# A softplus in an eight-sequence transformer kernel: the bound of 30 moves from ahead of the exponential to the logarithm

**Trace summary.** The page is one execution under the profiler, slowest core; times in us unless marked ns, Lnnn a source line. Parts: engine busy times, 40 slices in busy tenths (PEclk is TensorE's granted clock), DMA queues, the critical chain, the costliest instruction groups (busy, mean ns, idle before and its releaser), DMA issues. The chain is left out here.

```text
span 1011.1 us, 13064 instructions
## 1 busy us (share of the span) xinstructions
PE 791.6 (78%) x3904; PEld 544.1 (54%) x3904; DVE 600.1 (59%) x1495; ACT 567.6 (56%) x1002; POOL 489.3 (48%) x436
## 2 busy tenths in 40 slices
PE   7799997588888878998999847657574778777577
PEld 4588886344454445666776635435443444444255
DVE  6622333558877871223334497769755788787655
ACT  5744445544554206445544529957674888788533
POOL 1411202336543674124334756637774777457750
PEclk9899999799999978999989767977797999998789
DMA  9940000000000000000000524565656575643124
GB/s 345 425 115 1 0 1 1 1 1 1 0 1 1 0 1 1 1 0 1 1 1 29 182 63 135 193 176 166 211 194 195 177 223 156 194 129 102 50 77 126
DMA packets 75920, 92.89 MB, mean 92 GB/s; under 512 B 24032, under 2 KB 61920, under 8 KB 73808
## 3 DMA queue, kind: packets, MB, share of 16 engines
q1 hardware_dynamic: 65248, 65.87, 20.5%
q0 software_dynamic: 10464, 25.66, 8.0%
q10 hardware_dynamic: 144, 0.59, 0.2%
HBM read 45.95 MB, written 46.13 MB: 91 GB/s over the span
## 5 line engine op out<-in xcount | busy, mean ns | idle before, releaser
L2061 PE MATMUL PS<-TEMP,KEEP 128*128 x320 | 120.4, 520 | 34.3 <-ACT TEMP L1570 33.2
L767 POOL DMA_INDIRECT KEEP<-moved,small x96 | 106.2, 1107 | 74.6 <-issue 48.5
L672 POOL DMA_INDIRECT slots<-KEEP,small x96 | 100.4, 1045 | 46.3 <-issue 26.2
L1570 ACT ACTIVATE TEMP<-PS 128x512 f32<-128x512 f32 (+2 forms) x92 | 51.6, 562 | 92.1 <-DVE TEMP L1179 91.5
L2061 PEld LDWEIGHTS PS<-TEMP,KEEP 128*128 128x128 f32 x320 | 68.3, 229 | 63.3 <-issue 48.9
L1516 ACT ACTIVATE KEEP<-PS,TEMP 128x512 f32<-128x512 f32 x96 | 64.2, 690 | 55.4 <-PE PS L1947 54.2
L618 POOL TENSOR_TENSOR KEEP<-KEEP 128x1024 f32<-128x1024 f32 x32 | 63.8, 2007 | 53.4 <-PE PS L1865 51.6
L1947 PE MATMUL PS<-TEMP_R 128*128 128x512 f32 x288 | 77.7, 427 | 9.8 <-POOL TEMP_R L712 9.0
L2083 PE MATMUL PS<-KEEP,TEMP 128*64 128x128 f32 x480 | 39.1, 302 | 52.1 <-issue 20.9
L1947 PEld LDWEIGHTS PS<-TEMP_R 128*128 128x128 f32 x288 | 57.8, 203 | 26.9 <-POOL TEMP_R L712 9.9
L1865 PE MATMUL PS<-KEEP,TEMP 128*128 128x512 f32 x128 | 62.5, 616 | 9.5 <-DVE TEMP L958 8.2
(11 more groups left out here) (277 smaller groups left out, 1912.5 us busy)
## 6 DMA issues: line engine op xcount, KB each, us to landing
slots<-LX SPq DMA_DIRECT2D x14, 1024.0 KB, 25.3
moved<-LX SPq DMA_DIRECT2D x20, 512.0 KB, 3.6
TEMP<-slots SPq DMA_DIRECT2D x20, 512.0 KB, 4.1
TEMP<-experts SPq DMA_DIRECT2D x80, 64.5 KB
TEMP<-seconds SPq DMA_DIRECT2D x1, 3072.0 KB, 11.4
TEMP<-early SPq DMA_DIRECT2D x1, 2765.0 KB, 12.1
TEMP<-experts SPq DMA_DIRECT2D x80, 32.5 KB
TEMP<-slots SPq DMA_DIRECT2D x10, 258.0 KB, 3.6
```

The costliest lines, as they stand in the source:

```text
L672: pool.indirect_dma_start(dst, bass.IndirectOffsetOnAxis(ap=pos[:, h, 2 * m + k:2 * m + k + 1], axis=0), src, None).then_inc(SC[h], 16)
L767: pool.indirect_dma_start(G[:, n % 4, k, 0:w], None, src, bass.IndirectOffsetOnAxis(ap=pos[:, h, 2 * m + k:2 * m + k + 1], axis=0))\
L1570: act.activation(TG[:, g % 4, q_tiles(g, u), o:o + z - a], q_part(g, u, a, z), ACT.Tanh, scale=0.5)\
L2061: last = pe.matmul(o, hT[:, e % 3, P * j:P * (j + 1)], EW2[:, 384 * (j % 2):][:, bass.ds(at[j], n)], start=True, stop=True)
```

**Starting point.**

- median of 3 runs: 1012.21 us (1008.33 to 1015.1)
- the profiled execution: 1012.9 us, its span 1011.1 us
- instructions: 13064
- mean granted PE clock, share of full speed: 0.912

**Reference program.**

```
def _inl(ctrl, xs, vs, mu):
    a, b, g = jnp.split(ctrl, 3, axis=-1)
    v_next = sigmoid(a) * vs - softplus(b) * (xs - mu)
    x_next = xs + 0.1 * sigmoid(g) * v_next
    return (x_next, v_next)
```

**Change tried.**

`top_b`, its calls and its semaphore v_ab go. The exponential waits for the copies (v_b) and reads BC, two groups at once, in place of AB; it writes AB as before. It also waits for v_el, that is for the end of `moved_on` of the pair that had this AB before. The larger of the two becomes max(min(ln(1 + e^b), 30), b), a scalar_tensor_tensor in place of a tensor_tensor.

```diff
@@ SEMAPHORES
-p_t p_h p_q a_x a_g a_t a_l v_b v_ab v_c v_el v_up
+p_t p_h p_q a_x a_g a_t a_l v_b v_c v_el v_up
@@ DVE
-            def top_b(g):
-                dve.wait_ge(S["v_b"], UNIT_AT[g + 1])
-                b = BC[:, g % 4].rearrange("p j d -> p (j d)")
-                dve.tensor_scalar(AB[g // 2 % 2][:, g % 2], b, SOFT_TOP, None, ALU.min).then_inc(S["v_ab"], 1)
-
@@ elements
-                dve.tensor_tensor(b, b, soft, ALU.max).then_inc(S["v_c"], 1)
+                dve.scalar_tensor_tensor(b, soft, SOFT_TOP, b, ALU.min, ALU.max).then_inc(S["v_c"], 1)
@@ DVE, order of the steps
-            top_b(0)
             weights(0)
             for s in range(1, NG + 2):
...
                 if s < NG:
                     if unit_count(s) == 2:
                         copy_b(s, 1)
-                    top_b(s)
                 if s >= 2:
                     moved_on(s - 2)
@@ ACT
             def soft(b):
                 act.preload_act_table_set("natural_log_exp_and_others")
-                act.wait_ge(S["v_ab"], 2 * b + 2)
-                act.activation(AB[b % 2], AB[b % 2], ACT.Exp).then_inc(S["a_l"], 1)
+                act.wait_ge(S["v_b"], UNIT_AT[2 * b + 2])
+                need(act, S["v_el"], 2 * b - 2)
+                raw = BC[:, 2 * (b % 2):2 * (b % 2) + 2].rearrange("p g j d -> p g (j d)")
+                act.activation(AB[b % 2], raw, ACT.Exp).then_inc(S["a_l"], 1)
                 act.wait_ge(S["a_l"], 2 * b + 1)
                 act.activation(AB[b % 2], AB[b % 2], ACT.Ln, bias=1.0).then_inc(S["a_l"], 1)
                 act.preload_act_table_set("gelu_and_others")
```

**Forecast.** No engine is full: DVE's order, POOL's indirect DMAs and ACT, PE and DVE together bound successive stretches. Gains of 1.5 + 2.2 = 3.7 us from 1012.9 gave 1009.2, as a median 1008.5; range 1003.5 to 1013.0 us.

**Outcome.**

| | runs | median us | lowest to highest |
|---|---|---|---|
| before | 16 | 1008.86 | 1005.26 to 1017.27 |
| after | 16 | 1003.05 | 998.08 to 1013.82 |

The account below looks back on a forecast made before the run.

Parts of the forecast that it names:

- The level: Whole kernel before the change: median 1012.21 us, with the profiled execution of 1012.9 us taken as 0.7 above it.
- First stretch: 580 to 607 us: two clamps delay the sort and thus POOL, 1.07 and 0.45 us, together 1.5 us gained.
- 607 to 771: Stretch in us where POOL's 96 indirect DMAs set the length: gain 0, on either bound.
- POOL gets quicker: Rival, three POOL-bound stretches: 150 indirect DMAs each 0.09 us shorter, 14 us more gained, thus 995 us; chance 0.06.
- 771 to 906: Stretch in us of nine softplus rounds, where POOL is waited for by nobody: together 2.2 us gained, bounds 0 and 4.1.
- four rounds of 0.45: Softplus at 785.76, 865.83, 883.25 and 898.08 us: DVE alone is at the end, 0.45 us gained each, together 1.8.
- the two of 0.19: Rounds at 800.22 and 813.86 us: ACT waits for DVE with PE close behind, 0.19 us gained each, together 0.4.
- the three of 0: Rounds at 827.51, 841.00 and 853.94 us: the copy already waits for PE, gain 0.
- The fused maximum and ACT's wait: L1219 as scalar_tensor_tensor and the exponential waiting for the copies: each taken to change the time by 0.
- Nothing comes through: Rival: the contended stretch gives nothing and PE is late in every round, time 1012 us; chance 0.17.
- DVE's order is the bound throughout: Rival, whole softplus part: all 56 removed instructions give 0.45 us each, 25 us, so 987 us; chance 0.03.
- The fused max is dearer: Rival at L1219: the fused instruction takes up to twice the time, 10.0 us slower in all, 1022 us; chance 0.04.

Follow-up runs that it names:

- the 52 clamps: Two clamps, one behind the other, put into each of steps 4 to 29 of the changed kernel, 52 extra DVE instructions: 1005.06 us, ratio 0.9968.

**Why the prediction was right and wrong.**

**The level, the step that failed.** "As a median I give 1008.5" took 1012.21 as the kernel's level, from three runs that lay between 1008.33 and 1015.1. Sixteen runs put it at 1008.86, two sets of 35 at 1007.74 and 1008.23, 23 at 1008.31. So the base was some 3.4 to 4.5 us too high, as much as the whole gain, and the range, which went down 5 us from the forecast for the bounds of the terms, had no room for it: moved down by 3.35, it would have been 1000.2 to 1009.7 and held the 1003.05. The profiled execution, against which I made the sum (1012.9 us), had 4.56 us from a low granted clock in its first stretch alone. I had set its 0.7 us above the median as if that were all that was to be said on it.

**The sum of the gain held within what the runs can tell, with one term set too firmly.** 3.7 us, ratio 0.9963; measured 0.9944 (0.9918 to 0.9971), 5.8 us between the medians, and again 0.9962 (0.9931 to 0.9992). By its terms:

- *First stretch, 1.5 us.* 1.58 us by five profiles at a clock of 0.91 up to the copy. The size was right, the reason only in part: I had a clamp of 1.07 us beside POOL and one of 0.45. In fact a clamp there also decides what else falls beside POOL's work; with that work out of the way the two were worth 0.91. The 6.1 us between the first two profiles would have been a wrong reading of the change.
- *607 to 771, nothing "on either bound".* This is the second step that I would not repeat. The stretch from the first L681 to the first gather of phase 1 is on record in more profiles than the two I started from. With no clamps in steps 4 to 29 it took 161.33, 164.76, 163.14 (the kernel with two clamps in even steps 30 to 48, whose first pair falls into its end), 162.46 and 163.16 us, a mean of 163.0; with clamps in odd steps 161.71; with clamps in even steps or in all 166.40, 164.17 and 165.37, a mean of 165.3; with two in each step 166.87. POOL's 96 indirect DMAs in it were busy 101.3 to 103.6 us in the five and 103.9 to 105.8 in the three. So some 2 us (an estimate from eight profiles, whose clocks were not matched, with a scatter of 3.4 within one kernel) may have come through here after all, and on POOL's own instructions, as the rival "POOL gets quicker" had it, but at 0.03 us each in place of 0.09. They would make up what the sum lacks, 3.6 against 5.8. Against it stand the two kernels with POOL's work moved, 173.38 us with all clamps and 173.51 with none. So the term is not shown to be nothing, and not shown to be 2 either. The prediction also counted 14 pairs here, where the profile has 13 softplus, and passed over 16.57 us in which POOL waits between its last L681 and its first gather, for the store of phase 0's last group; that gap was 15.7 to 17.5 us in all kernels without POOL's work moved, with no order by clamps.
- *771 to 906, 2.2 us.* 2.0 us, in rounds at equal clock or of a length that didn't follow it. The four rounds of 0.45 gave 0.47, 0.46, 0.46 and, in the last, 0.34 (from the softplus to the first L690, 7.77 us before, 7.43 in the second profile); the two of 0.19 gave 0.15 each; the three of 0 gave 0. In the last POOL's own gather has become the later one, in both profiles of the changed kernel: the first L690 has the 0.30 us of a plain issue ahead of it (894.50 above), where it had waited for DVE before.
- *Afterwards, nothing.* 105.2 and 105.3 us.
- *Ahead of the softplus, nothing.* The last sum stood 2.9 us earlier in the first pair (559.19 and 556.25). Over all profiles it stood between 553.2 and 561.0 us, both ends in kernels with clamps, so this is scatter.
- *The fused maximum and ACT's wait, nothing.* 687 and 685 ns; 0.5 us idle in both.

**The rivals.** "Nothing comes through" is out, since both intervals of the changed kernel lie below 1. "DVE's order is the bound throughout", 987, is out by the time and by the 52 clamps. "POOL gets quicker" asked for a mean below 1.02 us; it is 1.06, and of its 14 us at most some 2 are left. Of the Trainium skill's sentence ("GPSIMD Engine Reference", section "Key points") the half on two SBUF inputs agrees with the first stretch, where two-input instructions took 1.75 us beside POOL's. The half on a two-port mode isn't refuted: beside the same work the clamp, with one input, took 1.04 to 1.32 us in place of 0.43. Whether the clamp runs in such a mode no run here shows. "The fused max is dearer" is out by 687 ns.

What stays open: between the ratios of 0.9944 and 0.9962, and of 0.996 with clamps in steps 0 to 3, lies less than the intervals are wide. How much of the 5.8 us between the first medians is more than 3.6 can't be told from the runs. Which clock an execution gets in the stretch up to 580 us was not steered by any of these kernels. Over whole executions the mean granted clock was 0.9157 in 93 runs of the kernel before and 0.9174 in 28 of the changed one. Within either kernel the runs were some 5.5 us shorter for 0.01 more, so 0.9 us of the gain could be the clock's (an estimate), and whether the edit has a part in that isn't shown.

**What to carry to other kernels.**

A median of three runs of a kernel that scatters by 1% is itself a term of the sum: give it its own error, and add it to the range when the effect is smaller than that. Before an instruction on a full path is priced, ask for each step who is second; here the same 0.45 us were worth 0.46, 0.15 or nothing, and every second one was free. Before two profiles are subtracted, set the granted clock of each stretch beside it; a difference that a second profile of the same kernel takes back belongs to neither version. And when many variants have been profiled, read one stretch in all of them: each one that leaves the stretch alone is one more sample of its scatter.

**What I had not expected of the hardware.**

- **POOL's tensor_tensor beside DVE.** While POOL's L656 and L658 run, DVE's scalar_tensor_tensor of 128x512 takes 1.75 instead of 0.68 us and four of 128x128 take 4.22 instead of 1.14. The clamp, with one input, is held up too: 1.32 instead of 0.43. Tiny ones suffer most for their size, as L1212, two of 128x4, in the changed kernel's step 3, against its step 2:

```profile
575.01 0.23 DVE L1212 SCALAR_TENSOR_TENSOR small<-TEMP,small 128x4 f32<-128x4 f32 x2
...
587.86 1.30 DVE L1212 SCALAR_TENSOR_TENSOR small<-TEMP,small 128x4 f32<-128x4 f32 x2
```

- **The reverse.** POOL's indirect DMA instructions, 0.97 us when alone, are held up when they start during a DVE instruction of two SBUF inputs. In the twelve profiles, from 600 us on, 463 of them met nothing on DVE and took 0.97 us on average, none over 1.00. The 1186 that started in such an instruction of 128x512 took 1.22, and 180 that started in a copy from PSUM 0.97. In the profile of before one that started at 941.53 took 1.25 us and ended 0.84 after the L1219 it had started in, and one took 2.71 us beside three such instructions in a row. Timelines of POOL and of DVE, before:

```profile
796.25 2.71 POOL L672 DMA_INDIRECT slots<-KEEP,small  x1 [0.30 <-issue]
...
796.15 0.68 DVE L1219 TENSOR_TENSOR TEMP<-TEMP,LX 128x512 f32<-128x512 f32 x1
796.75 0.68 DVE L1221 SCALAR_TENSOR_TENSOR TEMP<-TEMP,KEEP 128x512 f32<-128x512 f32 x1
797.36 0.68 DVE L1226 TENSOR_TENSOR TEMP<-TEMP,KEEP 128x512 f32<-128x512 f32 x1
```

  It ended at 798.96, 0.92 us after the last of them. Why the first was let go after one and not after three is open. The 35 that started in a clamp, with one input, took 1.05.
- **The granted clock as a draw.** The same kernel had 1.00 and 0.91 in the same 17 to 18 us, and 0.93 and 0.82 in one round of phase 2, worth 1.7 and 1.6 us. Small as they are, they are of the size of the effect that was to be measured.
